# Leftover tiles of an MLP on the whole array, and a loop of turns written out

### What is the reference?

```python
HID = int(DIM * 4 * 2 / 3)          # 682
h = (h - mu) / jnp.sqrt(var + 1e-05) * lg + lb
h = h @ w1 + b1                     # 256 -> 2 * 682
a, g = jnp.split(h, 2, axis=-1)
h = a * jax.nn.gelu(g, approximate=False)
x = x + h @ w2 + b2                 # 682 -> 256
```

### Which lines change?

The two 42-column pieces of w1 of a layer are kept in a tile of their own, 106 columns wide (42, a gap of 22 zero columns, 42), so that one matmul for each k writes partitions 0 to 105. The last tile of w2 is filled up with zero rows, so that its matmul goes over 128 rows. This takes more and smaller loads at the start, memsets of the gaps, and a wait of SyncE on these memsets. The hardware loop is gone: every period is written out, with chunk numbers as constants. `PERIOD` and `BEGIN` hold a new turn order for all five engines (of its strings the diff below shows one).

```diff
--- before.py
+++ after.py
@@ -29,6 +29,7 @@
 HID = 682
 HT = (HID + P - 1) // P
 HLAST = HID - (HT - 1) * P
+HWHOLE = HID - HLAST
 QK_SCALE = 8.0
 PAIRS = {"sA": (0, 1), "sB": (2, 3)}
 HID_TILES = {"": range(4), "2": range(4, HT)}
@@ -75,24 +76,24 @@
 
 THREADS = {"A": 0, "B": 1, "C": 2, "D": 3}
 PERIOD = {
-    "sp": "CBDDDAAADACCCCBBBBDDDDDAAAAACCCBBBBCCADAB",
+    "sp": "BBDDDCDAAAACCCBBBBDDDDADAAACACCBCBDBBCACA",
...
 }
 BEGIN = {
-    "sp": {"A": (3, 1), "B": (1, 1), "C": (1, 1), "D": (2, 1)},
-    "pool": {"A": (2, 1), "B": (23, 0), "C": (1, 1), "D": (3, 1)},
-    "act": {"A": (0, 1), "B": (36, 0), "C": (38, 0), "D": (7, 1)},
-    "pe": {"A": (0, 1), "B": (48, 0), "C": (0, 1), "D": (5, 1)},
-    "dve": {"A": (1, 1), "B": (58, 0), "C": (60, 0), "D": (9, 1)},
+    "sp": {"A": (3, 1), "B": (0, 1), "C": (2, 1), "D": (2, 1)},
+    "pool": {"A": (3, 1), "B": (23, 0), "C": (24, 0), "D": (4, 1)},
+    "act": {"A": (1, 1), "B": (35, 0), "C": (38, 0), "D": (7, 1)},
+    "pe": {"A": (1, 1), "B": (47, 0), "C": (0, 1), "D": (5, 1)},
+    "dve": {"A": (2, 1), "B": (58, 0), "C": (60, 0), "D": (8, 1)},
 }
 
 
@@ -129,7 +130,8 @@
         cw = sb("cw", KD, D)
         wqkv_s = [sb(f"wqkv_{l}", KD, 3 * INNER) for l in range(DEPTH)]
         wo_s = [sb(f"wo_{l}", AT, D) for l in range(DEPTH)]
-        w1_s = [sb(f"w1_{l}", KD, 2 * HID) for l in range(DEPTH)]
+        w1_s = [sb(f"w1_{l}", KD, 2 * HWHOLE) for l in range(DEPTH)]
+        w1_tails = [sb(f"w1_tails_{l}", KD, P // 2 + HLAST) for l in range(DEPTH)]
         w2_s = [sb(f"w2_{l}", HT, D) for l in range(DEPTH)]
         scales = [sb(f"scales_{l}", 4, AD) for l in range(DEPTH)]
         lgc, lbc = ([sb(f"{n}_{l}", KD) for l in range(DEPTH)] for n in ("lgc", "lbc"))
@@ -218,9 +220,9 @@
         XS_DMAS = 3 * 16
         SPLIT = 112
         MADE = 5 + 3 * UNITS
-        ZEROED = 1 + 3 * UNITS + DEPTH
+        ZEROED = 1 + 3 * UNITS + 3 * DEPTH
         MADE2 = 8
-        W_FIRST, GATES, W_REST = 16 * 4, 16 * 2, 16 * DEPTH * 18
+        W_FIRST, GATES, W_REST = 16 * 4, 16 * 2, 16 * DEPTH * 21
 
         class Prog:
 
@@ -257,37 +259,17 @@
             order, begin = PERIOD[name], BEGIN[name]
             ahead = [max(a + (at > 0) for at, a in begin.values()), min(a for at, a in begin.values())]
 
-            def period(c, number=True):
-
+            for c in range(-ahead[0], STEPS - ahead[1]):
                 at = {t: b[0] for t, b in begin.items()}
                 lead = {t: b[1] for t, b in begin.items()}
-                own = {}
                 for t in order:
                     u = THREADS[t]
                     if at[t] == order.count(t):
                         at[t], lead[t] = 0, lead[t] + 1
                     at[t] += 1
-                    chunk = c + lead[t]
-                    if number:
-                        if not 0 <= chunk < STEPS:
-                            continue
-                    else:
-
-                        if (t, lead[t]) not in own:
-                            reg = eng.alloc_register(f"chunk_{t}{lead[t]}")
-                            eng.reg_mov(reg, chunk)
-                            own[t, lead[t]] = eng.snap(reg, donate=True, min_val=0, max_val=STEPS - 1)
-                        chunk = own[t, lead[t]]
-                    prog.chunk[u], prog.first[u] = chunk, number and chunk == 0
-                    next(threads[t])
-
-            first_full, last_full = 1 - ahead[1], STEPS - 1 - ahead[0]
-            for c in range(-ahead[0], first_full):
-                period(c)
-            with eng.Fori(first_full, last_full + 1) as c:
-                period(c, number=False)
-            for c in range(last_full + 1, STEPS - ahead[1]):
-                period(c)
+                    if 0 <= c + lead[t] < STEPS:
+                        prog.chunk[u], prog.first[u] = c + lead[t], c + lead[t] == 0
+                        next(threads[t])
 
         def seen(u, l, first):
 
@@ -314,9 +296,12 @@
                 for l in range(DEPTH):
                     load(wqkv_s[l][:, :, :], wqkv[l].rearrange("(k p) n -> p k n", p=P), w_rest)
                     load(wo_s[l][:, :, :], wo[l].rearrange("(k p) n -> p k n", p=P), w_rest)
-                    load(w1_s[l][:, :, :], w1[l].rearrange("(k p) n -> p k n", p=P), w_rest)
+                    w1r = w1[l].rearrange("(k p) n -> p k n", p=P)
+                    for i, o in enumerate((0, HID)):
+                        load(w1_s[l][:, :, i * HWHOLE:(i + 1) * HWHOLE], w1r[:, :, o:o + HWHOLE], w_rest)
+                        c0 = HALF * (1 - i)
+                        load(w1_tails[l][:, :, c0:c0 + HLAST], w1r[:, :, o + HWHOLE:o + HID], w_rest)
                     load(w2_s[l][:, 0:HT - 1, :], w2[l, 0:(HT - 1) * P].rearrange("(k p) n -> p k n", p=P), w_rest)
-                    load(w2_s[l][0:HLAST, HT - 1, :], w2[l, (HT - 1) * P:HID], w_rest)
                     for i, s in ((0, qs), (2, ks)):
                         row = s[l].rearrange("(a n) -> a n", a=1)
                         half = AD // 2
@@ -331,6 +316,9 @@
                             load(dst[l][:, 0:HT - 1], b1[l, o:o + (HT - 1) * P].rearrange("(k p) -> p k", p=P), w_rest)
                             load(dst[l][0:HLAST, HT - 1:HT],
                                  b1[l, o + (HT - 1) * P:o + HID].rearrange("(p k) -> p k", k=1), w_rest)
+                sp.wait_ge(zeroed, ZEROED)
+                for l in range(DEPTH):
+                    load(w2_s[l][0:HLAST, HT - 1, :], w2[l, (HT - 1) * P:HID], w_rest)
 
             prog = Prog(None)
             at, again, before = prog.at, prog.again, prog.before
@@ -942,7 +930,7 @@
                         pe.wait_ge(act_done[u], at(act_done, u, f"gelu_{l}"))
                     elif s == "w1a2":
                         pe.wait_ge(dve_done[u], at(dve_done, u, f"hid_{l}"))
-                    c, o = (0, HID) if s[2] == "g" else (BANK, 0)
+                    c, o = (0, HWHOLE) if s[2] == "g" else (BANK, 0)
                     for n, j in enumerate(HID_TILES[s[3:]]):
                         if j == HT - 1:
                             continue
@@ -952,16 +940,14 @@
                     if s == "w1g2":
 
                         for k in range(KD):
-                            for p0, o in ((0, HID), (HALF, 0)):
-                                ins = mm(S[p0:p0 + HLAST, P:2 * P], w1_s[l][:, k, o + HID - HLAST:o + HID],
-                                         hT[u][:, k, 1:P + 1], start=k == 0, stop=k == KD - 1, skip_group_check=True)
+                            ins = mm(S[0:HALF + HLAST, P:2 * P], w1_tails[l][:, k, :], hT[u][:, k, 1:P + 1],
+                                     start=k == 0, stop=k == KD - 1)
                     ins.then_inc(*I(u, f"{s}_{l}"))
                     yield
                 elif s == "w2":
                     pe.wait_ge(dve_done[u], at(dve_done, u, f"hid2_{l}"))
                     for j in range(HT):
-                        m = P if j < HT - 1 else HLAST
-                        ins = mm(S[:, 0:D], big[u][0:m, 768 + j * P:768 + (j + 1) * P], w2_s[l][0:m, j, :],
+                        ins = mm(S[:, 0:D], big[u][:, 768 + j * P:768 + (j + 1) * P], w2_s[l][:, j, :],
                                  start=j == 0, stop=j == HT - 1)
                     ins.then_inc(*I(u, f"w2_{l}"))
                     yield
@@ -975,6 +961,9 @@
             v.memset(band[:], 0.0).then_inc(zeroed, 1)
             for t in (*VE, *S1, *S2, *row127):
                 v.memset(t[:], 0.0).then_inc(zeroed, 1)
+            for l in range(DEPTH):
+                v.memset(w1_tails[l][:, :, HLAST:HALF], 0.0).then_inc(zeroed, 1)
+                v.memset(w2_s[l][:, HT - 1, :], 0.0).then_inc(zeroed, 1)
             prog = Prog(dve_done)
             at, again, before, I = prog.at, prog.again, prog.before, prog.inc
```

More of the change, by code:

```diff
@@ L77 @@
 PERIOD = {
-    "sp": "CBDDDAAADACCCCBBBBDDDDDAAAAACCCBBBBCCADAB",
[L79 to L88, removed]
+    "sp": "BBDDDCDAAAACCCBBBBDDDDADAAACACCBCBDBBCACA",
+    "pool": "DCCACDCDCBAACBDBBAAACBDCDDCCDDADACBCAAAACDCABCBBBCDBBBBBACDBBDADDACACDBABACCBABCDDBABCADDDDA"
+          "CDBAAADBAC",
+    "act": "BAAACCADCCABACDBCACDCABBCBBBBACCBDBDDAAACDCBDCDBDDDABCDACAADAACCCCBCBBADACDBDBDBBDABDBCABCDA"
+          "CBDADADCABDCCDBDABDACABAAACCBACBDCCADBDCCBABBBADBDADBDDDCBDCCAAD",
+    "pe": "DBAADBCACABCADBBDCADBDCADCADBCABBADBCCACCDCABCACADCDDABAADCBCDCDBBDABBDDBACBDCABCDBADACCDAAB"
+          "CCBBDCACADADBDDBDBDCADBBDCAABBCCACDABBDCADACBDCADABCCBDDBABBADBCDACBDAABCAABDAACCDDACBCDDBCD"
+          "ABCABCAABDABBDDACDBBCBCCCDCA",
+    "dve": "DCCDCCCAACDAAACDAACBACBDACDDCACBBCBBBDBCACAADCBBBDBCCDBCADCACDDAACDCABACACABCDDDDCDBABAADDAB"
+          "ADDCBBCCBCDCBAABCCDDABBACBCDBBABCDCCAADDBBACBBBADDBBADABBCCCDBDBBDDDACABDDCADDCBBBDAAAAACCDD"
+          "BCBCACABDAACDCACADADCBBBABCBADCCDABABDBBCDDDDCDABACBBDDCDDABADAAABCDACBB",
 }
 BEGIN = {
[5 rows of a table removed]
[5 rows of a table added]
 }
```

### Where does the old version spend its time?

How to read it: one execution, slowest core, us unless ns; L and a number is a source line. 1 busy time by engine, 2 the same in 40 slices (tenths; PEclk the granted TensorE clock), 3 DMA queues, 4 the chain that set the end, 5 groups by cost and what they waited for, 6 DMA issues and landing times.

```text
span 2063.5 us, 45739 instructions
## 1 busy us (share of the span) xinstructions
PE 1934.5 (94%) x15232; PEld 1429.1 (69%) x15232; DVE 1576.6 (76%) x4815; ACT 1044.2 (51%) x2551; POOL 725.2 (35%) x1073
## 2 busy tenths in 40 slices
PE   6899998999989999899998999989999899998998
PEld 4576765768657676576765777657776576865776
DVE  7967789667886779967789677896778867798675
ACT  3365535565355643556435564255643556525563
POOL 2632255222452224522155222552214522254221
PEclk9999999999999999999999999999999999999999
DMA  6010100101001010010100101001010010100001
GB/s 217 2 36 26 44 24 1 46 17 56 12 12 36 17 57 12 12 36 17 57 12 12 36 17 58 11 12 36 17 57 12 12 36 17 62 6 15 32 15 45
DMA packets 58753, 64.50 MB, mean 31 GB/s; under 512 B 15996, under 2 KB 41104, under 8 KB 58512
## 3 DMA queue, kind: packets, MB, share of 16 engines
q1 hardware_dynamic: 53904, 57.24, 8.5%
q10 hardware_dynamic: 4608, 4.20, 0.6%
HBM read 19.43 MB, written 4.19 MB: 11 GB/s over the span
## 4 chain that ended last, share of the span: by engine, by line
PE 56%; DVE 21%; issue 15%; POOL 5%; ACT 1%; DVEq 0%; POOLq 0%; DMA 0%; SPq 0%
PE psum L950 10%; PE psum L964 6%; PE psum L902 5%; PE psum L861 5%; PE psum L928 4%; PE psum L919 4%; PE psum L884 4%; PE psum L851 3%; DVE big L1004 2%; DVE zz L1133 2%; PE psum L708 2%; DVE big L1155 2%; DVE big L1149 2%; PE psum L868 2%; PE psum L722 2%
## 5 line engine op out<-in xcount | busy, mean ns | idle before, releaser
L421 POOL TENSOR_TENSOR rstd<-ve,mhalf 128x1 f32<-128x1 f32 x192 | 112.4, 586 | 627.5 <-DVE ve L1218 376.6
L950 PE MATMUL psum<-hT,w 128*128 128x128 f32 x2560 | 324.0, 278 | 3.5 <-issue 3.3
L950 PEld LDWEIGHTS psum<-hT,w 128*128 128x128 f32 x2560 | 304.7, 193 | 29.5 <-issue 25.5
L569 ACT ACTIVATE big<-big,gr 128x256 f32<-128x256 f32 (+1 forms) x512 | 294.2, 578 | 48.9 <-DVE gr L1182 48.2
L538 POOL TENSOR_TENSOR zz<-zz,mhalf 128x16 f32<-128x16 f32 x64 | 186.3, 2911 | 170.4 <-DVE zz L1136 170.4
L861 PE MATMUL psum<-wqkv,hT 128*128 128x512 f32 x512 | 231.0, 594 | 0.0
L569 ACT ACTIVATE big<-psum 128x512 f32<-128x512 f32 (+2 forms) x192 | 136.4, 715 | 160.2 <-PE psum L861 137.9
L569 ACT ACT_TABLE_LOAD x151 | 193.7, 1283 | 35.0 <-issue 24.2
L1176 DVE CUSTOM_DVE_ANT_0 big<-psum,band 128x256 f32<-128x256 f32 (+1 forms) x512 | 187.8, 404 | 19.8 <-issue 19.2
L964 PE MATMUL psum<-w,big 128*128 128x256 f32 (+1 forms) x768 | 196.0, 397 | 3.3 <-DVE big L1235 3.3
L569 ACT ACTIVATE qT<-psum 128x512 f32<-128x512 f32 (+1 forms) x160 | 88.5, 553 | 203.4 <-PE psum L868 145.4
(11 more groups left out here) (141 smaller groups left out, 3710.6 us busy)
## 6 DMA issues: line engine op xcount, KB each, us to landing
K<-K SPq DMA_DIRECT2D x64, 256.0 KB, 2.4
V<-V SPq DMA_DIRECT2D x64, 256.0 KB, 2.5
K<-x SPq DMA_DIRECT2D x32, 128.0 KB, 2.1
x<-x SPq DMA_DIRECT2D x32, 128.0 KB, 2.4
out<-V ACTq DMA_DIRECT2D x32, 128.0 KB, 2.0
hT<-X SPq DMA_DIRECT2D x64, 56.0 KB, 1.9
wqkv<-wqkv SPq DMA_DIRECT2D x2, 1536.0 KB
w<-w SPq DMA_DIRECT2D x2, 1364.0 KB
```

What stands on the lines that cost most here:

```text
L421: g.tensor_tensor(rstd[u][:, :], ve[u][:, :], mhalf[:, 0:1], ALU.pow).then_inc(*I(u, name))
L569: return nc.scalar.activation(out_, in_, func, **kw)
L950: ins = mm(S[:, c + n * P:c + (n + 1) * P], w1_s[l][:, k, o + j * P:o + (j + 1) * P], hT[u][:, k, 1:P + 1], start=k == 0, stop=k == KD - 1)
```

### How fast was the old version?

| | |
|---|---|
| time, median of 3 | 2064.7 us |
| profiled execution | 2065.39 us, span 2063.5 us |
| granted TensorE clock, mean | 0.976 of full |
| PE busy | 1934.5 us (94%) |
| PEld busy | 1429.1 us (69%) |
| DVE busy | 1576.6 us (76%) |
| ACT busy | 1044.2 us (51%) |
| POOL busy | 725.2 us (35%) |
| instructions | 45739 |

### Faster or slower?

The kernel now needs 6.1% less time.

The changed kernel takes 1937.7 us (median of four, 1937.04 to 1938.51) against 2064.3 us for the kernel before beside it: a ratio of 0.939 (0.937 to 0.940), 126.5 us less. The forecast was 2039 us, with a range down to 2012. One launch of the kernel before, beside the kernels with extra waits further down, took 2738 us at a granted clock of 0.651 and is left out of their ratios. First the head of the changed kernel's page: the span, busy time by engine, and PE and its granted clock in 40 slices.

A forecast was written before the change was run, and what follows sets the result against it. TensorE, busy 94% of the span where the MLP is in flight, was taken to set the pace. 2064.7 - 12 (leftovers) - 12 (loop turns) - 3 (waits as constants) + 1 (loads, zeroing) = about 2039 us, range 2012 to 2062.

The forecast's parts named there:

- The turn order: New order of waits on all engines: could not be priced from the rows, put at zero with a spread of 20 us.
- The packed leftovers: MLP: w1 leftover matmuls save 7 us and w2 leftover on 128 rows 5 us, 12 us of TensorE, nearly all on path.
- The loop: Turns of the hardware loop: written-out periods save likely 2.5 us for each turn, 12 us over five passes.
- its register work: Waits become constants: what that spares on small VectorE steps was put at 3 us, a guess.
- The zero rows: Rows filling the w2 leftover to 128: they add no columns to the stream, so no cost was counted.
- the smaller loads and the zeroing: Tail loads and zeroing in the first 100 us, before the MLP: charged 1 us.
- The strongest way to the other side: Linear attention: new order makes TensorE wait for VectorE, 5 us more in each of eight periods, giving 2078; slower 0.09.

### Why the forecast missed: direction right, size a fifth

**The main cause.** The kernel became 126.5 us faster, and the forecast had 26. The new turn order brings most of the gain. Put alone into the kernel before, it took 1983.5 us against 2061.2, 78 us less; the loop written out alone took 2042.9, 18 less; the packed leftovers alone took 2051.3, 10 less. Put on one after another (order, then loop, then leftovers) the steps are 78, 21 and 25 us, 124 together; the 3 us up to 126.5 are the difference of the kernel before in the two sets of launches (2061.2 and 2064.3). Alone the three add up to 106, so they help each other.

**The turn order, put at zero with 20 us of spread.** This step failed, and with it the range of 2012 to 2062 us. The forecast said that the order could not be priced from the rows and may return idle time or make it; it measured 78 us by itself. The profile before did hold a bound on what an order can return: 129 us of idle TensorE, and a granted clock of 0.976. It also named who kept TensorE waiting; these are the waits of the kernel before (total us, times, longest us):

```profile
PE psum L902 <- DVE gr L1176: 30.5, 9, 4.2
...
PE psum L868 <- DVE big L1160: 12.0, 25, 1.3
```

One of them in its timeline, on VectorE and then on TensorE:

```profile
1109.62 0.42 DVE L1176 CUSTOM_DVE_ANT_0 big<-psum,band 128x256 f32<-128x256 f32 x1
...
1110.48 0.41 DVE L1098 TENSOR_TENSOR VE<-psum,X 128x256 f32<-128x256 f32 x1
1110.82 1.81 DVE L1155 TENSOR_TENSOR big<-big 128x1024 f32<-128x1024 f32 x1
1112.56 0.41 DVE L1176 CUSTOM_DVE_ANT_0 big<-psum,band 128x256 f32<-128x256 f32 x1
...
1113.38 1.97 PE L902 MATMUL psum<-ident,big 128*128 128x128 f32 x8 [3.71 <-DVE gr L1176]
```

TensorE's next turn is the transpose of softmax weights, which needs all masked scores (L1176). Between the two that are shown VectorE's order has two steps of other work, 2.1 us from 1110.48 to 1112.56. Over the whole span VectorE is busy 76%; here it does other work first. In the changed kernel the same transposes wait for 0.2 us in all:

```profile
L890 PE MATMUL psum<-ident,big 128*128 128x128 f32 x960 | 134.0, 275 | 0.2 <-DVE gr L1165 0.2
```

**What the wait costs beyond its length.** This is the second half, which the forecast left out wholly. In these windows of PE in the kernel before, the clock falls where TensorE stood (window: length, busy us (records), granted clock, DMA share, GB/s):

```profile
1106.00:1110.00 4.00, 3.67 (x28) 1.00 0.00 0
1110.00:1114.00 4.00, 0.62 (x3) 0.89 0.00 0
1114.00:1118.00 4.00, 4.00 (x21) 0.68 0.03 6
1118.00:1122.00 4.00, 4.00 (x29) 1.00 0.00 0
```

The eight transposes behind the wait took 1.97 us where such a group takes 1.09 at full clock (at 1119.89 in the same kernel). The new order is worth 78 us by the medians and 82 between the two profiled executions. Of these 82, 37 are idle time that is gone (129.0 to 91.8) and 44 are busy time of the same 15232 matmul records (1934.5 to 1890.1). A clock of 0.976 over 2063.5 us is 99 us at half speed and one of 0.994 over 1981.9 us is 24. In the stretches at half clock PE was busy for 92.8 us in the kernel before and for 19.1 with the new order; half of the difference, 37 us, is what the clock can account for. The rest, about 7 us, may be matmuls of unlike shapes that meet less often; that was not isolated. That a stall draws the clock down was tested by itself: eight stalls of 11.8 us put into the changed kernel lowered its clock from 0.997 to 0.975 and made the same matmuls 17.8 us dearer, while as many waits in small pieces left the clock at 0.997 (3.3 us dearer) and the kernel at 1956.6 us instead of 2049.0. The Trainium skill, "TensorE: Matmul & The Clock Gate", section "HAM oscillation — how this bites in real kernels", describes a loop in which TensorE waits in each pass and starts each time at half clock. The trace agrees: the clock was 0.50 inside one of the eight stalls (730 to 734 us) and 0.54 in the window with the first matmuls behind it.

One long wait is not the only way to it. In the kernel before the clock also fell at 1058.5 us, behind a stretch whose longest wait was 0.83 us, but in which PE was busy for only 2.64 of 4 us:

```profile
1054.00:1058.00 4.00, 2.64 (x14) 1.00 0.03 6
1058.00:1062.00 4.00, 3.71 (x56) 0.57 0.00 0
```

**The packed leftovers, 12 us of TensorE, nearly all on the path.** The leftovers did spare TensorE time, but the size was a third. The forecast took the leftover's own 0.57 us against 0.46 and the longer mean of the 42-row records. It left out the neighbours of the leftover, which are longer beside it too: the whole-array groups before and after the leftover take 0.54 and 0.64 us with the old halves and 0.44 and 0.54 with the packed tile, and the twelve records of w2, of which two were the 42-row leftover, 2.88 against 2.59. With the new order and the loop written out, busy time fell by 34.9 us and the end by 25 (1963.0 to 1937.7); on the old order, by 26.2 us and 10, since idle time grew by 13.9. "Nearly all on the path" holds on neither: 72% came through on the one and 38% on the other. That the 10 us on the old order lie near the forecast's 12 is luck, as a saving twice as large met waits that took about half of it back. The Trainium skill, "TensorEngine Tiling (Array Packing)", section "Key Properties", says that a change of the tiling mode makes TensorE drain. The rows agree in that the groups on both sides of the w1 leftover were about 0.1 us longer each; that a drain is what lengthened them was not isolated.

**The loop, 12 us for its turns and 3 for its register work.** Right in direction and near in size: 15 us forecast, 18 us measured on the old order and 21 us on the new. The turn itself shows in the timeline of the kernel before, where at one turn ScalarE stood 5.80 us and VectorE 3.38 with nothing to wait for; written out, one unit's stores stand 252 to 254 us apart in every period but the last, where they were 257 to 259 apart in the loop. On the old order part of this is the clock again: it was 0.982 in the profiled execution with the loop written out, and PE's busy time fell by 13.7 us for the same records. How much of it is the turn and how much the registers behind waits and addresses was not separated.

**The zero rows at no cost, and the smaller loads and the zeroing at 1 us.** Nothing in the runs speaks against it. The w2 records got shorter with 128 rows (382 ns in the mean for 432 of the 42-row ones), and the span of the kernel with packed leftovers alone fell.

**The strongest way to the other side** was a new order that makes TensorE wait 5 us more for VectorE in the linear attention of each period, 40 us in all. The sum did not come, but its mechanism did, in two places. These are the scores of the linear attention (L708, then L696) and a transpose behind them (L813, then L801), first in the kernel before:

```profile
L708 PE MATMUL psum<-big,V 64*128 64x512 f32 x512 | 147.4, 670 | 9.2 <-DVE big L1004 7.4 <-ACT K L569 1.8
...
L799 PE MATMUL psum<-ident,hn 128*128 128x128 f32 x64 | 14.9, 319 | 13.2 <-POOL hn L476 12.3
...
L813 PE MATMUL psum<-ident,hT 128*128 128x128 f32 x64 | 14.3, 305 | 2.2 <-DVE hT L1090 2.2
...
L792 PE MATMUL psum<-logG,tri 128*128 128x16 f32 x64 | 12.2, 266 | 17.5 <-DVE big L1004 15.3 <-issue 1.7
```

and in the changed kernel:

```profile
L696 PE MATMUL psum<-big,V 64*128 64x512 f32 x512 | 140.0, 640 | 26.6 <-DVE big L993 14.6 <-DVE VE L1087 10.5 <-ACT K L557 0.6
...
L801 PE MATMUL psum<-ident,hT 128*128 128x128 f32 x64 | 13.8, 298 | 19.7 <-DVE hT L1079 19.7
```

These two wait 35 us longer, mostly for VectorE. Other steps of the same block wait less: the sums of the gates (L792, 17.5 us before, none after) and the transpose of the gates (L799, 13.2 us before, none after). So the idle time ahead of the block's matmuls is 63 us before and 66 after, and what the order returned came from the transformer layers, whose matmuls had 61 us of it before and 15 after. The clock did not fall for these shorter waits: from 992 to 1072 us of the changed kernel PE was busy for 75.8 of 80 us at clock 1.00, where the kernel before had 89.6 of 100 us from 1030 to 1130, at clock 0.95.

### What carries over to other kernels?

Where one engine is busy 94% and the orders of several engines are written by hand, price the order first: the engine's idle time plus what it loses at half clock is the most that a better order can return (129 us and up to 50 us here, of which the new order returned 78), and the range must make room for it. Look for the waits of the bound engine, and what the engine that it waits for did in the meantime; one long wait can cost more than small ones far apart of the same sum. A matmul of another array shape is to be costed from the start of the group ahead of it to the start of the one after the group behind it, not by its own records.

### What did the runs show of the hardware that was not expected?

- TensorE worked through a wait on a semaphore that was already set in about 11.8 us / 240 = 49 ns, twice what had been estimated. Thirty at a time were mostly hidden: 64 such places added 15.8 us of idle time to the span, 240 at a time in eight places 93.7 us.
- A group of 42-column matmuls between whole-array ones made the groups on both sides 0.10 us longer, where they take 0.44 and 0.54 us beside a whole-array leftover. Two 42-row records at the end of a chain of twelve made it 0.29 us longer, 2.88 for 2.59.
- The granted clock was still 0.54 in the window that holds the first matmuls behind a stall (734 to 738 us) and 1.00 in the next: beside its 11.8 us of length a stall cost 2.2 us.
- The clock also fell without a long wait, at 1058.5 us of the kernel before, behind 4 us with 2.64 us of busy PE and no wait over 0.83 us.
